# Segment masks made in the logits stages, one bias row folded into another, semaphores cleared in ranges

## What was changed

A class Masks holds keep, lead, whole and wholecut in SBUF over a logits stage and its softmax stage. The logits stage loads keep and makes lead, whole and wholecut before its first tile; the softmax stage makes cut and leadcut alone, ahead of its wait for the logits. To make room, the convolutions' logits stages share four sloped buffers among their two passes instead of eight, and load Wr into the buffer of the sum. The row c is added to the MLP's second bias in the node stage of the second convolution, so the table X2 holds it already; the attention's logits stage loads X2 straight into x3, now in eight buffers, and has no addition. At the end of a stage the semaphores are cleared by ranges of consecutive numbers.

```diff
--- before.py
+++ after.py
+def runs(numbers):
+
+    firsts = [n for n in numbers if n - 1 not in numbers]
+    lasts = [n for n in numbers if n + 1 not in numbers]
+    return [range(a, b + 1) for a, b in zip(firsts, lasts)]
...
-                    for s in self.used:
-                        pool.sem_clear(s)
+                    for numbers in runs(sorted(s.num for s in self.used)):
+                        pool.sem_clear(numbers)
...
+class Masks:
+
+
+
+    def __init__(self, nc, name, stack, J):
+        sb = lambda n, shape: stack.enter_context(nc.sbuf_tensor(f"{name}{n}", shape, F32))
+        pair = lambda n: [sb(f"{n}{b}", [P, J]) for b in range(2)]
+        self.J = J
+        self.keep, self.lead = pair("keep"), pair("lead")
+        self.whole, self.wholecut = sb("whole", [1, 2, P]), sb("wholecut", [1, 2, P])
+
+    def load(self, sp, g, done):
+        for b, table in enumerate((g.KEEP, g.KEEPN)):
+            for h in range(H):
+                sp.dma_start(self.keep[b][CH * h:CH * (h + 1), :], table.rearrange("o (c j) -> (o c) j", j=self.J)).then_inc(done, 16)
+
+    def end(self, b):
+        return 0 if b else self.J - 1
+
+    def make(self, dve, loaded, steps, lead_made, turned, row):
+
+        dve.wait_ge(loaded, 8 * 16)
+        for b in range(2):
+            order = slice(None, None, -1) if b else slice(None)
+            dve.tensor_tensor_scan(self.lead[b][:, order], self.keep[b][:, order], self.keep[b][:, order], 1.0, ALU.mult, ALU.mult).then_inc(lead_made, 1)
+            dve.wait_ge(turned, b + 1)
+            dve.tensor_copy(self.whole[:, b, :], row(b)).then_inc(steps, 1)
+            dve.wait_ge(steps, b + 1)
+            dve.tensor_scalar(self.wholecut[:, b, :], self.whole[:, b, :], -1.0, BIG, ALU.add, ALU.mult)
+
+    def turn(self, pe, lead_made, ident, turned, row):
+
+        for b in range(2):
+            pe.wait_ge(lead_made, b + 1)
+            pe.matmul(row(b), self.lead[b][:, self.end(b):self.end(b) + 1], ident[:, :], start=True, stop=True).then_inc(turned, 1)
+
...
-        ident, wr, att = m.sb("ident", [P, P]), m.sb("wr", [D, H * D]), m.sb("att", [D, H, 32])
+        ident, att = m.sb("ident", [P, P]), m.sb("att", [D, H, 32])
...
-        sloped, leaky = m.sbs("sloped", [P, TILE], n=2 * H), m.sbs("leaky", [P, TILE], n=2 * H)
+        sloped, leaky = m.sbs("sloped", [P, TILE], n=H), m.sbs("leaky", [P, TILE], n=2 * H)
...
+        mask_row = lambda b: dots[b][0:1, 0:P]
+        masks_in, mask_steps, lead_made, lead_turned = (m.sem(n) for n in ("masks_in", "mask_steps", "lead_made", "lead_turned"))
...
-                sp.dma_start(wr[:, :], wr_in).then_inc(weights_in, 16)
+                sp.dma_start(wsum[:, :], wr_in).then_inc(weights_in, 16)
+                g.masks.load(sp, g, masks_in)
...
+                g.masks.turn(pe, lead_made, ident, lead_turned, mask_row)
...
+                        if j == 0:
+                            pe.wait_ge(mask_steps, c + 1)
...
-                            past(act, leaky_made[c], H * (j - 1) + h + 1)
-                            act.activation(sloped[H * c + h][:, :], z[h][:, :], ACT.Copy, scale=SLOPE).then_inc(sloped_made[c], 1)
+                            past(act, leaky_made[1 - c], H * (j - 1 + c) + h + 1)
+                            act.activation(sloped[h][:, :], z[h][:, :], ACT.Copy, scale=SLOPE).then_inc(sloped_made[c], 1)
...
+                g.masks.make(dve, masks_in, mask_steps, lead_made, lead_turned, mask_row)
...
-        ident, zero = m.sb("ident", [P, P]), m.sb("zero", [P, J])
+        ident = m.sb("ident", [P, P])
...
-        keep = [m.sb(f"keep{b}", [P, J]) for b in range(2)]
-        cut = [m.sb(f"cut{b}", [P, J]) for b in range(2)]
-        lead = [m.sb(f"lead{b}", [P, J]) for b in range(2)]
-        leadcut = [m.sb(f"leadcut{b}", [P, J]) for b in range(2)]
-        whole, wholecut = m.sb("whole", [1, 2, P]), m.sb("wholecut", [1, 2, P])
+        keep, lead, whole, wholecut = g.masks.keep, g.masks.lead, g.masks.whole, g.masks.wholecut
+        cut, leadcut = ([m.sb(f"{n}{b}", [P, J]) for b in range(2)] for n in ("cut", "leadcut"))
...
-        n_loads = 8 + 1 + self_loops + spread
+        n_loads = 1 + self_loops + spread
...
-                for b, table in enumerate((g.KEEP, g.KEEPN)):
-                    for h in range(H):
-                        sp.dma_start(keep[b][CH * h:CH * (h + 1), :], table.rearrange("o (c j) -> (o c) j", j=J)).then_inc(loaded, 16)
...
-                step(dve.memset(zero[:, :], 0.0))
-                step(dve.memset(ends[:, :], 0.0))
-                dve.wait_ge(loaded, 16 * n_loads)
+                dve.memset(ends[:, :], 0.0)
                 for b in range(2):
                     dve.tensor_scalar(cut[b][:, :], keep[b][:, :], -1.0, BIG, ALU.add, ALU.mult)
-                    step(dve.tensor_tensor_scan(order(lead[b], b), order(keep[b], b), zero[:, :], 1.0, ALU.mult, ALU.add))
-                    dve.tensor_scalar(leadcut[b][:, :], lead[b][:, :], -1.0, BIG, ALU.add, ALU.mult)
-                    turn()
-                    step(dve.tensor_copy(whole[:, b, :], row[:, :]))
-                    step(dve.tensor_scalar(wholecut[:, b, :], whole[:, b, :], -1.0, BIG, ALU.add, ALU.mult))
+                    last = dve.tensor_scalar(leadcut[b][:, :], lead[b][:, :], -1.0, BIG, ALU.add, ALU.mult)
+                step(last)
+                dve.wait_ge(loaded, 16 * n_loads)
                 if spread:
                     step(dve.tensor_tensor_scan(order(run, 1), order(keep[1], 1), order(es, 1), 0.0, ALU.mult, ALU.add))
...
-                for b in range(2):
-                    column(lead[b], b)
...
+        if final:
+            square_ones, b1, relu_b1, w2 = m.sb("square_ones", [P, P]), m.sb("b1", [P, 2]), m.sb("relu_b1", [P, 2, P]), m.sb("w2", [P, 2, D])
+        relu_made, c_done, b2_made = (m.sem(n) for n in ("relu_made", "c_done", "b2_made"))
...
-        n_weights = 1 + 2 * SUB
+        n_weights = 1 + 2 * SUB + (2 if final else 0)
...
+                if final:
+                    sp.dma_start(w2[:, :, :], g.mw2.rearrange("(j p) n -> p j n", p=P)).then_inc(weights_in, 16)
+                    with nc.allow_non_contiguous_dma("256 biases"):
+                        sp.dma_start(b1[:, :], g.mb1.rearrange("o (j p) -> p (o j)", p=P)).then_inc(weights_in, 16)
...
+                if final:
+                    pool.wait_ge(b2_made, SUB)
...
+                if final:
+                    pe.wait_ge(relu_made, 2)
+                    for j in range(2):
+                        last = pe.matmul(o_ps[3][:, 0, :], relu_b1[:, j, :], w2[:, j, :], start=(j == 0), stop=(j == 1))
+                    last.then_inc(c_done, 1)
+                    pe.wait_ge(b2_made, SUB)
...
+                if final:
+                    dve.memset(square_ones[:, :], 1.0).then_inc(set_once, 1)
+                    dve.wait_ge(set_once, 2)
+                    for j in range(2):
+                        dve.tensor_scalar(relu_b1[:, j, :], square_ones[:, :], b1[:, j:j + 1], 0.0, ALU.mult, ALU.max).then_inc(relu_made, 1)
+                    dve.wait_ge(c_done, 1)
+                    for a in range(SUB):
+                        dve.tensor_tensor(b2[:, a * D:(a + 1) * D], o_ps[3][:, 0, :], b2[:, a * D:(a + 1) * D], ALU.add).then_inc(b2_made, 1)
...
-        b1, relu_b1, w2, c = m.sb("b1", [P, 2]), m.sb("relu_b1", [P, 2, P]), m.sb("w2", [P, 2, D]), m.sb("c", [P, TILE])
         hs, hd, hdT = m.sbs("hs", [P, SUB, D]), m.sbs("hd", [P, SUB, D], n=4), m.sbs("hdT", [P, TILE], n=2)
         logit, logit_dst = m.sbs("logit", [H, TILE], n=2), m.sbs("logit_dst", [H, TILE], n=2)
-        x, x3, h4, total = (m.sbs(n, [P, SUB, D], n=4) for n in ("x", "x3", "h4", "total"))
+        x3, h4, total = m.sbs("x3", [P, SUB, D], n=8), m.sbs("h4", [P, SUB, D], n=4), m.sbs("total", [P, SUB, D], n=4)
...
+        mask_row = lambda b: d_ps[0:1, 0:P] if b else e_ps[1][0:1, 0:P]
+        masks_in, mask_steps, lead_made, lead_turned = (m.sem(n) for n in ("masks_in", "mask_steps", "lead_made", "lead_turned"))
+        h4_made, total_made = m.sem("h4_made"), m.sem("total_made")
...
-                sp.dma_start(w2[:, :, :], g.mw2.rearrange("(j p) n -> p j n", p=P)).then_inc(weights_in, 16)
-                with nc.allow_non_contiguous_dma("256 biases"):
-                    sp.dma_start(b1[:, :], g.mb1.rearrange("o (j p) -> p (o j)", p=P)).then_inc(weights_in, 16)
+
+                g.masks.load(sp, g, masks_in)
 
                 def load(d):
-                    past(sp, x3_made, d - 3)
-                    sp.dma_start(x[d % 4][:, :, :], node_rows(g.X2, d)).then_inc(x_in[d % 4], 16)
+                    past(sp, total_made, d - 7)
+                    sp.dma_start(x3[d % 8][:, :, :], node_rows(g.X2, d)).then_inc(x_in[d % 8], 16)
...
-                pe.wait_ge(relu_made, 2)
-                for j in range(2):
-                    last = pe.matmul(c_ps[:, :], relu_b1[:, j, :], w2[:, j, :], start=(j == 0), stop=(j == 1))
```

(63 more changed lines are left out.)

## What the kernel has to compute

```python
def gatv2_conv(x, src, dst, Wl, Wr, att, bias):          # second layer, twice
    xl = (x @ Wl).reshape(n, H, D)
    xr = (x @ Wr).reshape(n, H, D)
    m = jax.nn.leaky_relu(xl[src] + xr[dst], NEG_SLOPE)
    e = jnp.einsum('ehd,hd->eh', m, att)
    e_max = jax.ops.segment_max(e, dst, num_segments=n)
    ex = jnp.exp(e - e_max[dst])
    denom = jax.ops.segment_sum(ex, dst, num_segments=n)
    alpha = ex / (denom[dst] + 1e-16)
    out = jax.ops.segment_sum(alpha[:, :, None] * xl[src], dst, num_segments=n)
    return out.mean(axis=1) + bias

# third layer (GAT)
e = jax.nn.leaky_relu(s_src[src] + s_dst[dst], negative_slope=LEAKY_SLOPE)
# ... the same segment softmax, num / safe_den for each head ...
head_out = jax.nn.relu(num / safe_den[:, :, None])
hidden = jax.nn.relu(head_out.reshape(N, -1) @ mlp_W1 + mlp_b1)
return hidden @ mlp_W2 + mlp_b2

h = jnp.maximum(_layernorm(x, axis=-1), 0.0)              # before each layer
x = x + layer(h, src, dst, ...)
```

## The kernel as it stood

| | us |
|---|---|
| median of three runs | 5427.43 (5411.8 to 5464.48) |
| profiled execution, its own time | 5424.15 |
| its span in the profile | 5422.4 |
| VectorE busy in the span | 3382.2 (62%) |
| TensorE busy in the span | 3519.3 (65%) |
| ScalarE busy in the span | 2623.1 (48%) |
| GpSimd busy in the span | 3037.1 (56%) |

### Profiler output for the unedited kernel

One profiled execution on the slowest core, in us unless ns is written; L12 is line 12 of the kernel. 1 busy time (PEld: TensorE's weight loads), 2 busy tenths in 40 slices (PEclk: granted clock), 3 DMA queues, 4 the chain that ended last, 5 costly groups with the idle time before them and its releaser, 6 DMA issues. The chain is left out here.

```text
span 5422.4 us, 66530 instructions
## 1 busy us (share of the span) xinstructions
PE 3519.3 (65%) x14380; PEld 1930.3 (36%) x14380; DVE 3382.2 (62%) x10433; ACT 2623.1 (48%) x7510; POOL 3037.1 (56%) x2834
## 2 busy tenths in 40 slices
PE   1232378442888859979699958868846539962233
PEld 1232233221333326646343325545522115542232
DVE  1122289772444559979577769869958878862233
ACT  1222289792444526757455526659846634530000
POOL 4565577787556508879533214559975500026665
PEclk9566699655899979989799979979867759975555
DMA  7222288794333229946322239959858847742222
GB/s 270 72 79 78 65 283 280 299 407 160 98 104 108 97 76 311 301 151 199 111 78 83 71 121 326 328 190 296 284 184 276 275 147 220 231 166 79 83 92 64
DMA packets 657431, 968.12 MB, mean 179 GB/s; under 512 B 106659, under 2 KB 291012, under 8 KB 655168
## 3 DMA queue, kind: packets, MB, share of 16 engines
q1 hardware_dynamic: 589216, 825.57, 45.7%
q0 software_dynamic: 65856, 113.13, 7.3%
q10 hardware_dynamic: 2016, 25.69, 1.1%
HBM read 614.43 MB, written 355.45 MB: 179 GB/s over the span
## 5 line engine op out<-in xcount | busy, mean ns | idle before, releaser
L897 DVE TENSOR_TENSOR conv_logits_leaky<-conv_logits_z,conv_logits_sloped 128x512 f32<-128x512 f32 x784 | 529.9, 688 | 313.9 <-ACT conv_logits_sloped L840 160.9
L840 ACT ACTIVATE conv_logits_sloped<-conv_logits_z 128x512 f32<-128x512 f32 x784 | 456.0, 600 | 334.1 <-PE conv_logits_z L812 97.4
L805 PE MATMUL conv_logits_z<-conv_logits_hdT,conv_logits_wsum 128*128 128x512 f32 x784 | 395.4, 646 | 109.2 <-DVE conv_logits_leaky L897 56.3
L1159 PE MATMUL conv_aggregate_part<-conv_aggregate_weighed,conv_wlc 128*128 128x512 f32 x784 | 364.0, 607 | 46.7 <-DVE conv_aggregate_weighed L1241 46.6
L812 PE MATMUL conv_logits_z<-diffT,conv_logits_wl 128*128 128x512 f32 x784 | 360.7, 603 | 44.5 <-DVE conv_logits_leaky L897 44.5
L104 POOL DMA_INDIRECT conv_logits_hs<-H,idx x196 | 187.7, 958 | 265.8 <-PE conv_logits_hsT_ps L798 210.2
L1893 PE MATMUL mean_edges_counts_ps<-mean_edges_ident,mean_edges_counts 1*128 1x1 f32 x392 | 91.3, 350 | 362.6 <-issue 195.7
L359 DVE TENSOR_TENSOR_SCAN gine_edges_sumT<-gine_edges_keep,gine_edges_sumT,gine_edges_msgT 128x512 f32<-128x512 f32 x49 | 62.7, 1279 | 412.3 <-ACT gine_edges_msgT L401 291.0
L1241 DVE TENSOR_TENSOR conv_aggregate_weighed<-conv_aggregate_alpha,diffT 128x512 f32<-128x512 f32 x392 | 313.9, 860 | 6.8 <-DMA conv_aggregate_alpha<-ALPHA 6.8
L110 POOL DMA_INDIRECT AGG<-gine_edges_rows,idx x196 | 194.6, 993 | 208.1 <-ACT gine_edges_rows L406 105.4
L1404 PEld LDWEIGHTS conv_nodes_o_ps<-conv_wmean,conv_nodes_hT 128*128 128x128 f32 x1568 | 209.0, 207 | 232.4 <-DVE conv_nodes_hT L1425 122.8
(11 more groups left out here) (284 smaller groups left out, 10540.7 us busy)
## 6 DMA issues: line engine op xcount, KB each, us to landing
conv_aggregate_alpha<-ALPHA SPq DMA_DIRECT2D x392, 256.0 KB
HX<-gine_finish_hx SPq DMA_DIRECT2D x98, 512.0 KB
AGG<-gine_edges_zero ACTq DMA_DIRECT2D x14, 1792.0 KB
gine_mlp_x<-x SPq DMA_DIRECT2D x98, 256.0 KB
gine_mlp_agg<-AGG SPq DMA_DIRECT2D x98, 256.0 KB
YT<-gine_mlp_yT SPq DMA_DIRECT2D x98, 256.0 KB
gine_finish_x<-x SPq DMA_DIRECT2D x98, 256.0 KB
gine_finish_yT<-YT SPq DMA_DIRECT2D x98, 256.0 KB
```

The costliest lines, as they stand in the source:

```text
L805: pe.matmul(z[h][:, :], wsum[:, h * D:(h + 1) * D], hdT[j % 3][:, :], start=True, stop=True).then_inc(z_done[0], 1)
L840: act.activation(sloped[H * c + h][:, :], z[h][:, :], ACT.Copy, scale=SLOPE).then_inc(sloped_made[c], 1)
L897: dve.tensor_tensor(leaky[H * c + h][:, :], z[h][:, :], sloped[H * c + h][:, :], ALU.max).then_inc(leaky_made[c], 1)
L1159: last = pe.matmul(part[n % 2][:, :], g.wlc[:, h * D:(h + 1) * D], weighed[n % 2][:, h, :], start=(h == 0), stop=(h == H - 1))
```

## Forecast, written ahead of the run

It took softmax as a serial VectorE chain and the attention's logits as VectorE and ScalarE alternating, with transfers near their limit. 31 + 45 + 12 - 12 - 4 = 72 us faster gives 5355 us, range 5305 to 5410.

## Timing with the edit

Faster: a run takes 2.3% less time than it did.

The kernel after takes 5301.65 us (median of 10 runs, 5287.61 to 5353.94) beside 5429.86 us of the kernel before (10 runs): a ratio of 0.9765, with a 95% interval of 0.9719 to 0.9812. It is 2.35% faster, about 128 us (102 to 153 by the interval). The executions of the kernel before fall into two groups (5406 to 5433 and 5462 to 5488 us), those of most of the others too, and the ratios given here mix them; by the medians of the lower groups the kernel after is 124 us faster than the kernel before, and the four edits of the experiments, in their order, 23, 62, 23 and 33 us.

The account below looks back on a forecast made before the run.

Parts of the forecast that it names:

- the softmax stages: Three softmax stages: without mask work first, the first real step starts about 10.5 us earlier; about 31 us gained.
- the attention's logits stage: Bias add removed from the VectorE/ScalarE turn of 98 tiles: at most 68 us, credited 45 us.
- the clears: Semaphores cleared in ranges at stage ends: under 1 us for each of fifteen stages, 12 us gained in all.
- the heads: Three logits stages load and scan masks before their first tile: about 4 us each, 10 to 12 us lost.
- the bias row: Second convolution's node stage makes the bias row first: 4 us lost.
- The discount: Attention's logits: two thirds of 68 us credited, as DMA was at share 0.75, 242 GB/s; full use would need 323 us.

Follow-up runs that it names:

- the four edits of the experiments: Each on the kernel before, alone: x3 in eight buffers with the add kept (0.9918); bias row (0.9896); range clears (0.9931); masks moved to logits stages (0.9910).

## Looking back

### Why the prediction was wrong: a turn's cost read from a duration, a discount for a limit that was not there, and two small terms

The forecast was 5355 us (5305 to 5410); 5301.65 us were measured, 53 us below the forecast and 3 us below its range. Its sum was 72 us: 31 us from the softmax stages, 45 us from the attention's logits stage, 12 us from the clears, less 12 us for the masks at the heads of the logits stages and 4 us for the bias row. The sign and the places were right; the sizes of three terms were not, and all three missed to the same side. 128 us were measured between the medians, 136 us between the profiles.

**The main cause, and the step that failed.** The attention's logits stage went from 430.8 to 358.4 us, 72.4 us, of which 2.7 are the shorter pause at its end. With the bias row folded and nothing else changed it took 368.8 us, 62.0 less, where the forecast credited 45. The forecast said that the add's 0.69 us stand inside the turn between VectorE and ScalarE (from one tile's total, the row plus its normalized row, to the next one's), at most 68 us for 98 tiles, and credited two thirds of that, 45 us, because the DMA engines were at a share of 0.75. Both figures were wrong.

- The add cost 0.83 us of each turn. x3 had four buffers, and the add of tile d reuses the buffer that the total of tile d - 4 has just read; that total is the operation right before the add on VectorE. So the add waited for the total's very end, and started 0.83 us after it, where a step without such a wait starts 0.60 us after it. With x3 in eight buffers and the add kept, the add started at 0.60 us, two turns fell from 7.64 to 7.20 us, and the stage to 409.5 us. With the add gone as well, two turns take 5.99 us. 98 turns of 0.83 us would be 81 us. The 97 turns from the first total to the last took 372.7 us before and 301.3 after, 71.4 less; the other 10 are lost as the turns are less even, since the pace of 5.99 us for two would make 291.
- The trace lets the first of these be read without an experiment: the rows of the forecast had the total at 4400.94 and the add at 4401.77, 0.83 us apart, though the total lasts 0.69. The start-to-start distance was there, and the duration was taken. This fits the Trainium skill, Perfetto Trace Analysis, section "DVE / Act Engine Instruction": the next instruction may begin to fetch its data once the one before has executed, but a semaphore is updated only after all of its writes are acknowledged, which the profile counts in the duration. The measured 0.60 and 0.83 us agree with the two cases.
- There was no limit by transfers at 242 GB/s. The same stage ran at 255 GB/s with the eight buffers alone and at 293 GB/s, a share of 0.86, after the change. The share of 0.75 was what the turns asked for. The discount did not follow from the forecast's own figures either: the 323 us that it gave the transfers at full use leave room for all of the 68 us, as 431 less 68 is 363. And another stage of the kernel before had shown more, 301 GB/s at a share of 0.90 in the second convolution's aggregate:

```profile
core 0: us, PE busy (x) PEld busy (x) DVE busy (x) ACT busy (x) POOL busy (x), PEclk, DMA share, GB/s
3209.59:3596.04 386.45, 305.34 (x1374) 184.15 (x1374) 333.35 (x1082) 220.15 (x785) 192.84 (x150) 0.95 0.90 301
```

**The clears.** The forecast put them at under 1 us for each of fifteen stages, 12 us in all, and said that no row prices it. With the range clears alone, the pauses between stages fell from 84.2 to 58.6 us, so this term was 26 us, and 1 us more at the end of the last stage. The price was in the trace of the kernel before, though in none of the rows that the forecast read: behind the first convolution's logits stage 35 single clears start from 1952.2 to 1954.7 us, some 0.07 us each. That pause fell from 4.43 to 2.64 us.

**The heads.** The forecast charged 12 us for making the masks before the first tiles. With the masks moved and nothing else changed, the logits stages differed by -3.4, +2.3 and -1.0 us, so no cost shows. They do delay the first tile, by 5.2 us in the first convolution, but the third tile came 104.8 us after the stage's begin instead of 104.2. Between the first tile and the third, ScalarE gets on by single operations 5 to 6 us apart while GpSimd issues its first ring of gathers, and the third tile comes 14 us after the last of these is issued, with the masks and without; a first tile that is 5 us late delays nothing behind that. Why ScalarE is slow in that time, and what the third tile waits for, was not tried.

**The bias row in the node stage.** The forecast charged 4 us for making it. The first transposes of that stage do start 14.5 us after its begin instead of 11.5, but the stage is not longer: 387.8 us against 392.4, of which 2.3 are the shorter pause at its end, and 388.3 us with the bias row alone. It took from 389.2 to 393.1 us in the three profiles of kernels that leave it alone, so a cost of 3 us is neither shown nor ruled out.

**What was right.** The softmax stages, 31 us: the first step on the logits starts 10.9 us earlier, and the three stages are 11.3, 11.6 and 11.4 us shorter, clears included.

**What stays open.** The softmax stages (34.3 us), the attention's logits (72.4 us) and the pauses behind the other stages (21.0 us) make 127.7 of the 136.3 us between the two profiles. The other 8.6 us are differences of some us in the other stages. The largest is 6 us in the first convolution's node stage, which the change leaves alone and which took between 282.3 and 290.5 us in the six profiles. They are put down to variation, which is not shown. Nor is it shown why the turns of the kernel after are less even.

### What to carry to other kernels

Price an operation in a chain by the distance between the starts of its neighbours, not by its own duration: a wait for the operation right before it, here set by a ring of buffers that is one turn too short, adds to it and goes when it goes. A share of the DMA engines below that of the kernel's own busiest stages is not by itself a limit, so ask how fast another stage moved its data before discounting a gain. Work put at the head of a stage that is waiting for its first gathers can be free, and the single clears of a stage's semaphores are not: look at the pause between the stages.

### What the runs showed of the hardware that was not expected

A wait for the operation just before on VectorE cost 0.2 us: 0.83 us from start to start with it, 0.60 without, for the same 128x512 operation of 0.69 us. The Trainium skill, VectorE: DVE Perf Modes, section "The DRAIN you can't avoid", has chained operations take the same time with a semaphore after each as with one after the last. No run here repeats that; a wait on the operation just before is another matter, and here it was not free.

Single clears of semaphores start some 0.07 us apart (35 from 1952.2 to 1954.7 us). Clearing by ranges shortened a pause by 0.05 to 0.06 us for each single clear, an estimate from 1.8 us with 35 semaphores, 0.5 us with 10, and 25.6 us with the 453 of the first 14 stages.
